# Feed-forward stage: down products two slices behind the gate and up products

## The chip, the cores and the metric

The kernel runs on one core of one Trainium2 chip. The metric is the device time of one execution in microseconds, as the median of the runs shown. A core has five engines that work beside each other and meet at semaphores: TensorE (PE, matrix products), VectorE (DVE), ScalarE (ACT), GpSimd (POOL) and SyncE (SP, which starts transfers).

## What is computed

Two transformer layers on a tensor of 2 x 2048 tokens with 256 channels: a recurrent attention and a mixture of experts, then a softmax attention and a feed-forward layer. The change concerns the last two steps: the projection of the attention's output with its residual and layer norm, and the feed-forward layer with its residual.

```python
def _L1_attn_ref(x, w_att_val, wv_w, wv_b, out_w, out_b):
    ...
    o = o.transpose(0, 2, 1, 3).reshape(b, t, e)
    return o @ out_w.T + out_b

def _L1_ffn_ref(x, w_gate, w_up, w_down):   # DIM 256, HIDDEN 768, weights scaled by 1/127
    ...
    gate = jnp.einsum('bsd,hd->bsh', x, wg)
    up = jnp.einsum('bsd,hd->bsh', x, wu)
    h = jax.nn.silu(gate) * up
    return jnp.einsum('bsh,dh->bsd', h, wd)
...
    x = x + _L1_attn_ref(_layernorm(x, axis=-1), ...)
    x = x + _L1_ffn_ref(_layernorm(x, axis=-1), ...)
```

## The kernel before

The kernel is a sequence of phases: `phase_a`, `phase_t`, `phase_d`, `phase_m`, `phase_e` (the softmax attention) and `phase_f`, in which everything here happens. The order of work on each engine is written out by hand, and every meeting point is a wait on a counting semaphore.

`phase_f` goes over the 4096 tokens in NG = 8 groups of GTOK = 512 tokens. `groups` runs `first` for group 0 and then `step(g, after)` for each group; `after` names the next group, whose projection and norm are done inside the step. The last group has no `after`. The hidden dimension of 768 is cut into HC = 6 slices of 128.

For slice m of a group:

- TensorE, `up(m)` (line 1819): 4 gate products into `psG[m % 2]` and 4 up products into `psU[m % 2]`, 512 columns each. The input rows `xh` are kept as a high and a low half, hence two products for each of two blocks of channels. It waits for `h_done`, until slice m-2 has been read from the same banks.
- ScalarE (line 1714): `sg` = Silu of `psG`.
- VectorE (line 1765): `hf` = `psU` times `sg`, which frees both banks (`h_done`).
- ScalarE (line 1719): `hp[.., 0]`, the high half of `hf`.
- VectorE (line 1769): `hp[.., 1]`, the low half (`hl_done`).
- TensorE, `down(m)` (line 1829): 8 products of 256 columns that add slice m to the group's sum `psY`. The stationary operand is `hp`, both halves.

`hf` and `hp` have two buffers each, picked by m % 2. After the last slice VectorE adds the residual (`yo`, line 1774), and SyncE stores the group's rows.

Woven into these slices are the steps for the next group: ScalarE gathers the attention output (`gather`, line 1687, after the high half of slice 0); TensorE transposes it (`turn_output`, line 1789 on `f_ot`), ScalarE keeps that (`keep`, line 1691, after the high half of slice 1), and TensorE projects it (`project`, line 1800). VectorE adds the residual and takes moments and the reciprocal root (line 1741 to `rstd`, after slice 2's low half). ScalarE normalizes (`norm`, line 1696, after the high half of slice 3), TensorE transposes the normed rows (`turn_normed`, line 1789 on `f_xn`), ScalarE rounds them (`round_high`, line 1703, after slice 5's Silu) and VectorE takes the low half (`round_low`, line 1755, before the low half of slice 5).

Of the kernel before, what the change touches and what calls it, by code (L numbers as in the profile page):

```python
# [5 lines left out]
P = 128  # L6
ALU = mybir.AluOpType
ACT = mybir.ActivationFunctionType
# [4 lines left out]
F32R = mybir.dt.float32r  # L13
# [9 lines left out]
GTOK = GT * P  # L23
# [12 lines left out]
HC = HID // P  # L36
# [1587 lines left out]
            turn_output(NH - 1, NH - 1)  # L1624


def phase_f(nc, T, W, out):

    X, ident, O2, wg, wu, wd = T["X"], T["ident"], T["O2"], T["wg"], T["wu"], T["wd"]
    with ExitStack() as c:
        sb = lambda n, s, dt=F32: c.enter_context(nc.sbuf_tensor("f_" + n, s, dt))
# [5 lines left out]
        st = sb("st", [P, GT, 6]); mv = sb("mv", [P, GT, 2])  # L1639
        ve = sb("ve", [P, GT]); ti = sb("ti", [P, GT], I32); tj = sb("tj", [P, GT], I32); tt = sb("tt", [P, GT])  # L1640
        rs = sb("rs", [P, GT]); nm = sb("nm", [P, GT])
        sg = sb("sg", [P, 2, GTOK]); hf = sb("hf", [P, 2, GTOK]); hp = sb("hp", [P, 2, 2, GTOK], F32R)
        yo = sb("yo", [P, GT, D])

        psT = ps("psT", [P, KC, GTOK]); psY = ps("psY", [P, GT, D])
# [6 lines left out]
        down_done = sem("down_done"); y_done = sem("y_done"); stored = sem("stored")  # L1652
        block = c.enter_context(nc.Block())
        GB = NG // B

        def groups(eng, first, step):


            o2 = lambda b, i: O2[:, b * H:(b + 1) * H, bass.ds(i * GT, GT), :]
            first(0, o2(0, 0))  # L1660
            for b in range(B):
                with eng.Fori(0, GB - 1) as i:
                    step(i + b * GB, (i + (b * GB + 1), o2(b, i + 1)))
                step(b * GB + GB - 1, ((b + 1) * GB, o2(b + 1, 0)) if b < B - 1 else None)

# [16 lines left out]
        @block.scalar  # L1682
        def _(act):
            a = nc.scalar

            def gather(g, o2):
                a.activation(ot[:].rearrange("p t (h e) -> p t h e", h=H), o2.rearrange("p h t e -> p t h e"), ACT.Copy).then_inc(gathered, 1)

            def keep(g):
                act.wait_ge(turned_o, g + 1)  # L1690
                a.activation(otT[:], psT[:], ACT.Copy).then_inc(kept_o, 1)

            def norm(g):
                act.wait_ge(stats, g + 1)
                for j in range(GT):
                    last = a.activation(xn[:, j], X[:, bass.ds(g * GT + j, 1)].rearrange("p a c -> p (a c)"), ACT.Identity,
                                        bias=nm[:, j:j + 1], scale=rs[:, j:j + 1])
                last.then_inc(normed, 1)

            def round_high(g):  # L1700

                act.wait_ge(turned, g + 1)
                a.activation(xh[:, 0], psT[:], ACT.Copy).then_inc(high, 1)  # L1703

            def first(g, o2):
                gather(g, o2)
                keep(g)
                norm(g)
                round_high(g)

            def step(g, after):
                for m in range(HC):
                    act.wait_ge(g_done, g * HC + (m + 1))
                    a.activation(sg[:, m % 2], psG[m % 2][:], ACT.Silu, scale=FSCALE).then_inc(silu_done, 1)  # L1714
                    if after and m == HC - 1:
                        round_high(after[0])
                    act.wait_ge(h_done, g * HC + (m + 3))
                    act.wait_ge(down_done, g * HC + (m + 1))
                    a.activation(hp[:, m % 2, 0], hf[:, m % 2], ACT.Copy).then_inc(hh_done, 1)  # L1719
                    if after and m == 0:  # L1720
                        gather(*after)
                    if after and m == 1:
                        keep(after[0])
                    if after and m == 3:
                        norm(after[0])

            groups(act, first, step)

        @block.vector
        def _(dve):  # L1730
            v = nc.vector
            ch = Chain(dve, chain)
            dve.sem_inc(stored, 16)
            dve.sem_inc(y_done, 1)
            dve.sem_inc(h_done, 2)

            def residual(g):
                xs = X[:, bass.ds(g * GT, GT)]
                dve.wait_ge(biased, g + 1)
                dve.wait_ge(projected, g + 1)  # L1740
                ch.link(v.tensor_tensor(xs, xs, psP, ALU.add))  # L1741
                for j in range(GT):
                    last = v.bn_stats(st[:, j], X[:, bass.ds(g * GT + j, 1)].rearrange("p a c -> p (a c)"))  # L1743
                return last

            def moments(g, after_stats):
                ch.link(after_stats)
                for j in range(GT):
                    last = v.bn_aggr(mv[:, j], st[:, j])
                ch.link(last)  # L1750
                rstd(v, ch, mv[:], ve[:], ti[:], tj[:], tt[:], rs[:], nm[:]).then_inc(stats, 1)

            def round_low(g):
                dve.wait_ge(high, g + 1)
                v.tensor_tensor(xh[:, 1], psT[:], xh[:, 0], ALU.subtract).then_inc(low, 1)  # L1755

            def first(g, o2):
                moments(g, residual(g))
                round_low(g)
                ch.clear()  # L1760

            def step(g, after):
                for m in range(HC):
                    dve.wait_ge(silu_done, g * HC + (m + 1))
                    v.tensor_tensor(hf[:, m % 2], psU[m % 2][:], sg[:, m % 2], ALU.mult).then_inc(h_done, 1)  # L1765
                    if after and m == HC - 1:
                        round_low(after[0])
                    dve.wait_ge(hh_done, g * HC + (m + 1))
                    v.tensor_tensor(hp[:, m % 2, 1], hf[:, m % 2], hp[:, m % 2, 0], ALU.subtract).then_inc(hl_done, 1)  # L1769
                    if after and m == 2:  # L1770
                        moments(after[0], residual(after[0]))
                dve.wait_ge(down_done, g * HC + (HC + 2))
                dve.wait_ge(stored, g * 16 + 16)
                v.scalar_tensor_tensor(yo[:].rearrange("p t c -> p (t c)"), psY[:].rearrange("p t c -> p (t c)"), FSCALE * FSCALE,
                                       X[:, bass.ds(g * GT, GT)].rearrange("p t c -> p (t c)"), ALU.mult, ALU.add).then_inc(y_done, 1)
                ch.clear()

            groups(dve, first, step)

        @block.tensor  # L1780
        def _(pe):
            t = nc.tensor
            pe.wait_ge(w_loaded, 32)
            pe.sem_inc(down_done, 2)

            def turn(src, signal):
                for k in range(KC):
# [15 lines left out]
            def turn_normed(g):  # L1803
                pe.wait_ge(normed, g + 1)
                turn(xn, turned)
# [6 lines left out]
            def step(g, after):  # L1812
                def up(m):
                    pe.wait_ge(h_done, g * HC + (m + 1))
                    for w, o in ((wg, psG[m % 2]), (wu, psU[m % 2])):
                        n = 0
                        for k in range(KC):
                            for part in range(2):
                                last = t.matmul(o[:], w[:, k, m * P:(m + 1) * P], xh[:, part, k], start=(n == 0), stop=(n == 2 * KC - 1))  # L1819
                                n += 1  # L1820
                    last.then_inc(g_done, 1)

                def down(m):
                    pe.wait_ge(hl_done, g * HC + (m + 1))
                    if m == 0:
                        pe.wait_ge(y_done, g + 1)
                    for j in range(GT):
                        for part in range(2):
                            last = t.matmul(psY[:, j], hp[:, m % 2, part, j * P:(j + 1) * P], wd[:, m],  # L1829
                                            start=(m == 0 and j % 2 == 0 and part == 0), stop=(m == HC - 1 and part == 1),  # L1830
                                            skip_group_check=True)
                    last.then_inc(down_done, 1)

                pe.wait_ge(low, g + 1)
                for m in range(HC):
                    up(m)
                    if after and m == HC - 1:
                        turn_normed(after[0])
                    if m >= 1:
                        down(m - 1)  # L1840
                    if after and m == 1:
                        turn_output(after[0])
                    if after and m == 2:
                        project(after[0])
                down(HC - 1)

            groups(pe, first, step)

# [73 lines left out]
```

## Time and profile before

| | us |
|---|---|
| median of 3 runs | 2877.37 |
| lowest, highest | 2873.51, 2880.83 |
| profiled execution, its time | 2869.79 |
| its span in the trace | 2867.6 |
| TensorE busy over the span | 2457.3 (86%) |
| VectorE busy | 2037.7 (71%) |
| ScalarE busy | 1438.4 (50%) |
| mean granted TensorE clock | 0.923 |

The trace holds the start and duration of each instruction and, ahead of an idle stretch, which engine's semaphore ended it. The granted clock is TensorE's, as a share of its full speed. Neighbouring instructions of one line are merged into one row. TensorE's matmuls overlap, so the duration of a merged row runs a little into the next row; the pitch from one row's start to the next says what a step costs. A row in the trace that shows line 1800 under `f_ow` covers the projection's 16 products.

### The profile page before, as it was taken

The page shows a single profiled execution, that of the slowest core. Times are in us where ns is not written, and L with a number is a line of the kernel's source. Part 1 is how long each engine was busy: PE and PEld are TensorE (multiplying, and loading weights), DVE is VectorE, ACT ScalarE, POOL GpSimd, SP SyncE. Part 2 cuts the span into 40 slices and gives each one's busy share as a digit, 9 for nine tenths or more (in the row PEclk, how much of TensorE's full clock was granted, in tenths as well). Part 3 has the DMA queues.
Part 4 walks back from the last instruction along what each step waited for, and adds up shares of the span by engine and source line. Part 5 has one row for each costly group of instructions (what it writes and reads, how often), then busy time and mean ns, then how long its engine had stood idle before and what let it go on. Part 6 is the DMA issues. An engine that isn't in the chain of part 4 may idle for free. (4 is left out here: it accounts for less than half of the span.)

```text
span 2867.6 us, 51041 instructions
## 1 busy us (share of the span) xinstructions
PE 2457.3 (86%) x17672; PEld 1141.7 (40%) x17672; DVE 2037.7 (71%) x3794; ACT 1438.4 (50%) x1819; POOL 318.0 (11%) x652
## 2 busy tenths in 40 slices
PE   4604578879999949999999999999999999995787
PEld 3503466646666612332332332323323233323666
DVE  6477323356565549998998998989989899943554
ACT  4501134333333212666666666666666666673443
POOL 2410034531222220000000000000000000002000
PEclk9756798889999966999999999999999999998999
DMA  3343655400212131001010101010101001000000
GB/s 127 118 118 89 187 152 145 118 16 4 70 37 74 37 99 48 24 23 32 16 31 17 30 16 31 16 31 16 31 17 31 22 25 31 16 5 6 15 22 22
DMA packets 128119, 140.97 MB, mean 49 GB/s; under 512 B 27504, under 2 KB 103664, under 8 KB 127216
## 3 DMA queue, kind: packets, MB, share of 16 engines
q1 hardware_dynamic: 127856, 137.56, 17.0%
q8 instruction: 154, 2.52, 0.4%
q14 instruction: 109, 0.89, 0.1%
HBM read 82.56 MB, written 54.53 MB: 48 GB/s over the span
## 5 line engine op out<-in xcount | busy, mean ns | idle before, releaser
L1443 DVE TENSOR_REDUCE e_mx<-e_psM 128x1 f32<-128x512 f32 x2048 | 1315.7, 686 | 136.3 <-PE e_psM L1555 129.1
L1530 ACT ACTIVATE e_Pt<-e_psS 128x1024 f32<-128x1024 f32 x1024 | 992.2, 1021 | 533.5 <-PE e_psS L1564 530.4
L1555 PE MATMUL e_psM<-e_XS,e_QS 96*128 96x512 bf16 x2048 | 725.2, 394 | 30.6 <-DMA e_XS<-xp 20.3
L1564 PE MATMUL e_psS<-e_QS,e_XS 128*128 128x512 bf16 x2048 | 611.1, 380 | 17.2 <-issue 15.5
L1575 PE MATMUL e_psO<-e_Pt,e_Vh 128*32 128x512 f32 x4096 | 549.8, 609 | 0.7 <-ACT e_Pt L1530 0.7
L1555 PEld LDWEIGHTS e_psM<-e_XS,e_QS 96*128 96x128 bf16 x2048 | 197.7, 97 | 671.3 <-DVE e_mx L1443 474.1
L1564 PEld LDWEIGHTS e_psS<-e_QS,e_XS 128*128 128x128 bf16 x2048 | 197.8, 99 | 219.5 <-ACT e_Pt L1530 28.3
L1505 POOL TENSOR_TENSOR e_M<-e_mneg,e_one 128x16 bf16<-128x16 f32 x32 | 7.1, 223 | 1453.1 <-DVE e_mneg L1448 1453.1
L1207 ACT ACTIVATE m_sg<-m_psG 128x512 f32<-128x512 f32 x64 | 38.2, 597 | 258.4 <-PE m_psG L1263 258.4
L1575 PEld LDWEIGHTS e_psO<-e_Pt,e_Vh 128*32 128x32 f32 x4096 | 80.8, 108 | 215.7 <-issue 214.1
L1068 DVE SCALAR_TENSOR_TENSOR X<-m_psY,m_wt,X 128x256 f32<-128x256 f32 x256 | 106.0, 476 | 47.0 <-PE m_psY L1271 47.0
L764 DVE COPY d_S<-d_psS 16x128 f32<-16x128 f32 x126 | 35.4, 281 | 133.1 <-PE d_psS L870 132.1
L1047 DVE TENSOR_TENSOR m_hh<-m_psU,m_sg 128x512 f32<-128x512 f32 x64 | 44.2, 690 | 112.2 <-PE m_psU L1263 106.6
L1263 PE MATMUL m_psG<-m_xnT,m_wg 128*128 128x512 f32 x256 | 123.3, 604 | 0.3 <-issue 0.3
L1271 PE MATMUL m_psY<-m_wd,m_hh 128*128 128x256 f32 x512 | 121.1, 379 | 2.3 <-DVE m_hh L1047 1.3
L1263 PE MATMUL m_psU<-m_xnT,m_wu 128*128 128x512 f32 x256 | 121.0, 595 | 0.0
L1271 PEld LDWEIGHTS m_psY<-m_wd,m_hh 128*128 128x128 f32 x512 | 97.1, 190 | 43.1 <-issue 31.1
L487 PE MATMUL t_psT<-ident,t_later 128*128 128x128 f32 x64 | 13.5, 346 | 100.2 <-DMA t_later<-tt 100.2
L1829 PE MATMUL f_psY<-wd,f_hp 128*128 128x256 f32 x384 | 57.4, 293 | 47.1 <-DVE f_hp L1769 47.1
L856 PE MATMUL d_psS<-d_S,d_whole 128*128 128x128 f32 x504 | 83.9, 317 | 0.0
L1263 PEld LDWEIGHTS m_psU<-m_xnT,m_wu 128*128 128x128 f32 x256 | 49.1, 192 | 62.1 <-issue 62.1
L856 PEld LDWEIGHTS d_psS<-d_S,d_whole 128*128 128x128 f32 x504 | 70.9, 217 | 6.6 <-issue 1.7
(233 smaller groups left out, 2307.6 us busy)
## 6 DMA issues: line engine op xcount, KB each, us to landing
e_QS<-qp SPq DMA_DIRECT2D x192, 64.0 KB, 2.5
e_XS<-xp SPq DMA_DIRECT2D x192, 64.0 KB, 2.5
kv<-a_vs SPq DMA_DIRECT2D x8, 1024.0 KB, 5.5
d_kn<-kv SPq DMA_DIRECT2D x32, 256.0 KB, 3.0
d_kg<-kv SPq DMA_DIRECT2D x64, 128.0 KB, 2.8
d_tbd<-tn SPq DMA_DIRECT2D x128, 64.0 KB, 2.2
vx<-m_vst SPq DMA_DIRECT2D x8, 1024.0 KB, 6.3
e_Vh<-vx SPq DMA_DIRECT2D x32, 256.0 KB, 2.7
```

The costliest lines, as they stand in the source:

```text
L856: last = t_.matmul(psS[:, b, q, 0:4 * d], whole[:], S[:, b, q], start=True, stop=False, skip_group_check=True)
L1047: v.tensor_tensor(hh[:, k % 2], psU[k % 2][:], sg[:, k % 2], ALU.mult).then_inc(h_done, 1)
L1068: v.scalar_tensor_tensor(xs, psY[:, j], wt[g % 2][:, j, e:e + 1], xs, ALU.mult, ALU.add).then_inc(y_used, 1)
L1207: a.activation(sg[:, k % 2], psG[k % 2][:], ACT.Silu).then_inc(silu_done, 1)
L1263: last = t.matmul(o[k % 2][:], w[:, kc, e], xnT[g % 2][:, kc], start=(kc == 0), stop=(kc == KC - 1))
L1271: last = t.matmul(psY[:, j], hh[:, k % 2, j * P:(j + 1) * P], wd[:, k % NE], start=True, stop=True)
L1443: v.reduce_max(mx[r % 2][:, t, q:q + 1], psM[place(t * NQC + q) % MB][:], AX.X).then_inc(max_used, 1)
L1530: a.activation(Pt[kt % 2][:, half * 2 * QC:(half + 1) * 2 * QC], psS[half][:].rearrange("p a c -> p (a c)"), ACT.Exp, scale=float(d) ** -0 ...
L1555: t_.matmul(psM[at % MB][:], QS[r % RING][0:KR, t * P:(t + 1) * P], XS[r % RING][0:KR, q * QC:(q + 1) * QC], start=True, stop=True).then_i ...
L1564: last = t_.matmul(psS[half][:, q], XS[r % RING][:, kt * P:(kt + 1) * P], QS[r % RING][:, q0:q0 + QC], start=True, stop=True)
L1575: last = t_.matmul(psO[32 * j:32 * j + 32], Vh[r % 2][:, kt], Pt[kt % 2][:, j * QC:(j + 1) * QC], start=(kt == 0), stop=(kt == KT - 1))
L1829: last = t.matmul(psY[:, j], hp[:, m % 2, part, j * P:(j + 1) * P], wd[:, m], start=(m == 0 and j % 2 == 0 and part == 0), stop=(m == HC - ...
```

## The change

TensorE does `down(m - 2)` after `up(m)` where it did `down(m - 1)`, and the last two down products follow the last slice together. `hf` and `hp` get three buffers, picked by m % 3. The semaphore `down_done`, which guards reuse of `hp`, starts at 3 in place of 2, and the wait ahead of the residual sum counts accordingly. Nothing else in the program differs; lines after the first edit move by 3 or 4.

```diff
@@ -1624,6 +1624,9 @@
...
+LAG = 2
+
@@ -1639,7 +1642,7 @@
...
         rs = sb("rs", [P, GT]); nm = sb("nm", [P, GT])
-        sg = sb("sg", [P, 2, GTOK]); hf = sb("hf", [P, 2, GTOK]); hp = sb("hp", [P, 2, 2, GTOK], F32R)
+        sg = sb("sg", [P, 2, GTOK]); hf = sb("hf", [P, LAG + 1, GTOK]); hp = sb("hp", [P, LAG + 1, 2, GTOK], F32R)
         yo = sb("yo", [P, GT, D])
@@ -1652,6 +1655,7 @@
...
         GB = NG // B
+        RH = LAG + 1
@@ -1716,7 +1720,7 @@
...
                     act.wait_ge(down_done, g * HC + (m + 1))
-                    a.activation(hp[:, m % 2, 0], hf[:, m % 2], ACT.Copy).then_inc(hh_done, 1)
+                    a.activation(hp[:, m % RH, 0], hf[:, m % RH], ACT.Copy).then_inc(hh_done, 1)
                     if after and m == 0:
@@ -1762,14 +1766,14 @@
...
                     dve.wait_ge(silu_done, g * HC + (m + 1))
-                    v.tensor_tensor(hf[:, m % 2], psU[m % 2][:], sg[:, m % 2], ALU.mult).then_inc(h_done, 1)
+                    v.tensor_tensor(hf[:, m % RH], psU[m % 2][:], sg[:, m % 2], ALU.mult).then_inc(h_done, 1)
                     if after and m == HC - 1:
...
                     dve.wait_ge(hh_done, g * HC + (m + 1))
-                    v.tensor_tensor(hp[:, m % 2, 1], hf[:, m % 2], hp[:, m % 2, 0], ALU.subtract).then_inc(hl_done, 1)
+                    v.tensor_tensor(hp[:, m % RH, 1], hf[:, m % RH], hp[:, m % RH, 0], ALU.subtract).then_inc(hl_done, 1)
                     if after and m == 2:
                         moments(after[0], residual(after[0]))
-                dve.wait_ge(down_done, g * HC + (HC + 2))
+                dve.wait_ge(down_done, g * HC + (HC + RH))
                 dve.wait_ge(stored, g * 16 + 16)
@@ -1781,7 +1785,7 @@
...
             pe.wait_ge(w_loaded, 32)
-            pe.sem_inc(down_done, 2)
+            pe.sem_inc(down_done, RH)
@@ -1826,7 +1830,7 @@
...
                         for part in range(2):
-                            last = t.matmul(psY[:, j], hp[:, m % 2, part, j * P:(j + 1) * P], wd[:, m],
+                            last = t.matmul(psY[:, j], hp[:, m % RH, part, j * P:(j + 1) * P], wd[:, m],
                                             start=(m == 0 and j % 2 == 0 and part == 0), stop=(m == HC - 1 and part == 1),
@@ -1836,13 +1840,14 @@
...
                         turn_normed(after[0])
-                    if m >= 1:
-                        down(m - 1)
+                    if m >= LAG:
+                        down(m - LAG)
                     if after and m == 1:
...
                         project(after[0])
-                down(HC - 1)
+                for m in range(HC - LAG, HC):
+                    down(m)
```

How this moves TensorE's work is seen in the order of its instructions. The first place is the start of a group in the loop of `phase_f`. Before (`f_psG` and `f_psU` are the gate and up products of a slice, `f_psY` its down product, `f_psT` with `f_ot` the transposes of the attention output):

```order
L1819 MATMUL f_psG<-f_xh,wg 128x512 x4
L1819 MATMUL f_psU<-f_xh,wu 128x512 x4
L1829 MATMUL f_psY<-wd,f_hp 128x256 x8
L1793 REGISTER_ALU
L1789 MATMUL f_psT<-ident,f_ot 128x128 x8
L1814 REGISTER_ALU
L1819 MATMUL f_psG<-f_xh,wg 128x512 x4
L1819 MATMUL f_psU<-f_xh,wu 128x512 x4
L1829 MATMUL f_psY<-wd,f_hp 128x256 x8
L1800 MATMUL f_psT<-f_ow,f_otT 128x256 x8
```

The same place of the changed kernel, from slice 1's gate products to the projection (`f_ow`):

```order
L1823 MATMUL f_psG<-f_xh,wg 128x512 x4
L1823 MATMUL f_psU<-f_xh,wu 128x512 x4
L1797 REGISTER_ALU
L1793 MATMUL f_psT<-ident,f_ot 128x128 x8
L1818 REGISTER_ALU
L1823 MATMUL f_psG<-f_xh,wg 128x512 x4
L1823 MATMUL f_psU<-f_xh,wu 128x512 x4
L1833 MATMUL f_psY<-wd,f_hp 128x256 x8
L1804 MATMUL f_psT<-f_ow,f_otT 128x256 x8
```

The down product between slice 1 and the transposes is gone, and one down product stands ahead of the projection in place of two.

The second place is the end of a group, from slice 4's gate products to the loop's end (`f_xn` are the normed rows of the next group). Before:

```order
L1819 MATMUL f_psG<-f_xh,wg 128x512 x4
L1819 MATMUL f_psU<-f_xh,wu 128x512 x4
L1829 MATMUL f_psY<-wd,f_hp 128x256 x8
L1814 REGISTER_ALU
L1819 MATMUL f_psG<-f_xh,wg 128x512 x4
L1819 MATMUL f_psU<-f_xh,wu 128x512 x4
L1789 MATMUL f_psT<-ident,f_xn 128x128 x8
L1829 MATMUL f_psY<-wd,f_hp 128x256 x16
L1662 REGISTER_ALU
```

And now:

```order
L1823 MATMUL f_psG<-f_xh,wg 128x512 x4
L1823 MATMUL f_psU<-f_xh,wu 128x512 x4
L1833 MATMUL f_psY<-wd,f_hp 128x256 x8
L1818 REGISTER_ALU
L1823 MATMUL f_psG<-f_xh,wg 128x512 x4
L1823 MATMUL f_psU<-f_xh,wu 128x512 x4
L1793 MATMUL f_psT<-ident,f_xn 128x128 x8
L1833 MATMUL f_psY<-wd,f_hp 128x256 x24
L1666 REGISTER_ALU
```

The rows read alike up to the last product: the down product between slices 4 and 5 is slice 2's now and was slice 3's, and behind the transposes stand three down products (24 matmuls) where two stood.

## Rows read from the trace of the kernel before

**Rows 1.** Timeline of TensorE, group 0: start, duration, instruction, count, idle time before

```profile
2628.41 2.07 PE L1819 MATMUL f_psG<-f_xh,wg 128*128 128x512 f32 x4 [2.45 <-DVE f_xh L1755]
...
2634.77 1.21 PE L1829 MATMUL f_psY<-wd,f_hp 128*128 128x256 f32 x8 [0.97 <-DVE f_hp L1769]
...
2659.54 1.20 PE L1829 MATMUL f_psY<-wd,f_hp 128*128 128x256 f32 x8 [2.03 <-DVE f_hp L1769]
```

**Rows 2.** By stretch, groups 4 and 5: length, PE, PEld, DVE, ACT, POOL busy, clock, DMA

```profile
2752.10:2781.10 29.00, 22.77 (x131) 19.24 (x130) 15.66 (x36) 12.00 (x19) 0.00 (x0) 1.00 0.05 19
2781.10:2811.70 30.60, 24.21 (x131) 20.66 (x130) 15.73 (x36) 11.99 (x19) 0.00 (x0) 0.94 0.05 17
```

**Rows 3.** Waits from 2628.4 us on: total, times, longest

```profile
PE f_psY L1829 <- DVE f_hp L1769: 47.1, 23, 3.4
```

**Rows 4.** Timeline of group 4: start, duration, instruction, idle time before it

```profile
2752.18 1.09 PE L1819 MATMUL f_psG<-f_xh,wg 128*128 128x512 f32 x4
...
2755.58 0.63 ACT L1719 ACTIVATE f_hp<-f_hf 128x512 fp32r<-128x512 f32 x1 [0.76 <-DVE f_hf L1765]
2756.12 1.04 ACT L1687 ACTIVATE f_ot<-O 128x1024 f32 x1
...
2756.99 1.21 PE L1829 MATMUL f_psY<-wd,f_hp 128*128 128x256 f32 x8 [0.99 <-DVE f_hp L1769]
...
2758.04 1.03 PE L1789 MATMUL f_psT<-ident,f_ot 128*128 128x128 f32 x8
...
2759.11 1.03 ACT L1691 ACTIVATE f_otT<-f_psT 128x1024 f32<-128x1024 f32 x1
...
2761.70 3.62 PE L1800 MATMUL f_psT<-f_ow,f_otT 128*128 128x256 f32 x16
...
2764.97 1.28 PE L1819 MATMUL f_psG<-f_xh,wg 128*128 128x512 f32 x4
2765.56 1.22 DVE L1741 TENSOR_TENSOR X<-X,f_psT 128x1024 f32 x1 [1.89 <-PE f_psT L1800]
...
2771.16 0.69 DVE L1765 TENSOR_TENSOR f_hf<-f_psU,f_sg 128x512 f32<-128x512 f32 x1
...
2772.42 2.06 ACT L1696 ACTIVATE f_xn<-X,f_nm,f_rs 128x256 f32 x4
...
2773.29 1.19 PE L1829 MATMUL f_psY<-wd,f_hp 128*128 128x256 f32 x8 [3.38 <-DVE f_hp L1769]
...
2775.72 0.63 ACT L1719 ACTIVATE f_hp<-f_hf 128x512 fp32r<-128x512 f32 x1 [0.76 <-DVE f_hf L1765]
...
2777.24 1.03 ACT L1703 ACTIVATE f_xh<-f_psT 128x1024 fp32r<-128x1024 f32 x1 [0.28 <-PE f_psT L1789]
...
2779.44 0.68 DVE L1769 TENSOR_TENSOR f_hp<-f_hf,f_hp 128x512 fp32r<-128x512 f32 x1
2780.17 1.20 PE L1829 MATMUL f_psY<-wd,f_hp 128*128 128x256 f32 x8 [1.86 <-DVE f_hp L1769]
2781.20 1.09 PE L1819 MATMUL f_psG<-f_xh,wg 128*128 128x512 f32 x4
```

**Rows 5.** Busy time and clock: slice 5 of group 1; after group 0's last wait

```profile
2682.70:2686.00 3.30, 3.30 (x10) 2.47 (x9) 1.38 (x2) 1.27 (x3) 0.00 (x0) 0.51 0.00 0
...
2659.50:2664.00 4.50, 4.46 (x24) 3.85 (x24) 1.92 (x2) 0.63 (x2) 0.00 (x0) 1.00 0.13 45
```

**Rows 6.** Timeline of TensorE, the last group

```profile
2842.35 1.09 PE L1819 MATMUL f_psG<-f_xh,wg 128*128 128x512 f32 x4
...
2848.19 1.09 PE L1819 MATMUL f_psG<-f_xh,wg 128*128 128x512 f32 x4
...
2850.03 1.11 PE L1829 MATMUL f_psY<-wd,f_hp 128*128 128x256 f32 x8
2850.97 1.09 PE L1819 MATMUL f_psG<-f_xh,wg 128*128 128x512 f32 x4
...
2861.61 1.20 PE L1829 MATMUL f_psY<-wd,f_hp 128*128 128x256 f32 x8 [1.58 <-DVE f_hp L1769]
```

## The prediction

> **What bounds the kernel now.** I read the busy times by stretch first, to see which part the change can reach. The feed-forward stage runs from 2628.41 us [rows 1] to the end, in eight groups of 512 tokens. Groups with a successor take 30.6 us, one of them 29.0 [rows 2]. TensorE is busy for 23 or 24 us of such a group, VectorE for 16 and ScalarE for 12. No engine is full, so the stage is bound by waits between engines.
>
> Then the table of waits: TensorE's only large wait in the stage is that of the down products (line 1829) for VectorE's low halves (line 1769), 47.1 us in 23 pieces [rows 3]. The timeline of group 4 shows where they lie. I count its times from 2752.18, the start of slice 0's gate products [rows 4]:
> - down(0) starts at 4.81 after 0.99 idle;
> - down(3) starts at 21.11 after 3.38 idle;
> - down(5) starts at 27.99 after 1.86 idle, and the next group begins at 29.02.
>
> The middle one is not a wait for slice 3's own arithmetic. VectorE begins the next group's residual sum at 13.38 and goes on with its moments and reciprocal root, and slice 3's product hf stands behind them, at 18.98. This chain hangs on the projection, which TensorE starts at 9.52.
>
> [...]
>
> **What the change removes, adds and moves.** Instructions and their sizes stay. TensorE's order inside a group becomes up0, up1, transposes of the attention output, up2, down0, projection, up3, down1, up4, down2, up5, transposes of the normed rows, down3, down4, down5. The orders of ScalarE, VectorE, GpSimd and SyncE stay. I redo one group, with the durations of group 4.
>
> Prices first. One slice's gate and up products take 1.84 (2848.19 to 2850.03), a down product 0.94 (to 2850.97) when it didn't wait [rows 6]; after a wait it takes 1.05 (4.81 to 5.86 in group 4), and I charge the other groups of matmuls 0.1 for a wait too. From the end of an up slice to the earliest start of its down product lie 4.81 - 1.84 = 2.97 us of sigmoid product, hf, high half and low half [rows 4].
>
> The start of a group: up0 and up1 end at 3.68. Down(0) no longer stands there. The transposes do, and they need ScalarE's gather, which runs from 3.94 to 4.98 [rows 4]. Before, the wait for slice 0's low half covered that; now TensorE waits for the gather itself, until 5.05, so of down(0)'s wait only the 1.05 of its own work goes from this place and 0.24 of waiting is added. Transposes, one up slice and one down product took 9.52 - 5.86 = 3.66 before the projection; they take that again, and 0.08 for the wait: the projection starts at 8.79 instead of 9.52. Its input, kept by ScalarE from 6.93 to 7.96, is there. What this is worth is 0.73.
>
> The middle: VectorE starts the residual sum 3.86 after the projection, at 12.65, and hf of slice 3 follows 5.60 later, at 18.25 (it was 18.98) [rows 4]. TensorE needs 3.27 for the projection (to 12.06), then up3, down1, up4 and down2, 2 x 1.84 + 2 x 0.94, and some 0.2 for the switch from the projection: 17.8. Here the change adds a wait at a new place: up5 may not write its banks before hf of slice 3 has read them, at 18.25 + 0.69 = 18.94, so TensorE is idle from 17.8 to 19.0. Before it was idle from 17.6 to 21.1. Queued behind it are the transposes of the normed rows. They need ScalarE's normalization, which starts 1.26 after hf of slice 3 and lasts 2.06 (to 21.57); up5 ends at 20.9, so that is another 0.7.
>
> The end: ScalarE's high half of slice 4 comes 4.56 after hf of slice 3, since it stands behind the normalization and slice 4's Silu: 22.81 [rows 4]. Before, slice 5's Silu waited for TensorE's up5; now up5 is done by 20.9, and the Silu follows directly, 0.54 later (as the gather follows a high half: 3.40, 3.94), and the rounding of the next group's rows another 0.54 later, at 23.89 (the transposes, done by 22.6, are no longer late). From that rounding to slice 5's low half lie 2.20, to down(5) another 0.73: 26.82. TensorE does down3 until 23.4, waits for slice 4's low half until 24.2, does down4, and waits 1.6 for slice 5's. The next group starts at 26.82 + 1.03 = 27.85.
>
> So the period is 27.85 where a full-clock group had 29.02: 1.17 a group, no more. Idle time is cut into five waits of 1.37, 1.2, 0.7, 0.8 and 1.6 instead of three. The second term is the clock: the 3.4 us idle stretch is gone, and the longest left, 1.6, is shorter than those of 1.86 and 2.03 after which TensorE kept 1.00 [rows 1, 4, 5]. I take it that no low stretch is left. Nothing in the trace shows five shorter waits in a row, so this term has both ends: all gone, or a low stretch in each of seven groups at 1.55 each. That price is a row too: group 0 starts at the low clock and reaches its first down product after 6.36 us instead of 4.81 [rows 1].
>
> The last group has no successor and no such chain: up0 to up2 end at 5.52, then come down0, up3, down1, up4, down2, up5 (to 13.9) and down3, down4 under the chain of slice 5; down5 starts at 13.9 + 2.97 = 16.85. It started at 2861.61 - 2842.35 = 19.26 [rows 6]. Gain 2.4.
>
> **The sum.** Seven groups took 2842.35 - 2628.41 = 213.94. They will take 7 x 27.85, and 1.55 for the cold start: 196.50. That is 17.4 less (8.2 by the order, 9.2 by the clock). With 2.4 for the last group it is 19.8. The profiled execution of 2869.8 becomes 2850.0. It ran 7.6 faster than the median of the three timed ones, 2877.4, which becomes 2857.6. The third buffers add no instruction, and no transfer or queue is touched: the store of a group's rows comes once a group as before.
>
> [...] The 3.38 idle repeats at the same place in all seven groups [rows 3, 4]. [...]
>
> **Rivals.**
> - *The clock falls anyway.* The last 9 us of a group keep four waits, 4.3 us together, where two made 5.2. For it: nowhere in the trace of before do so many pauses follow one another. Against it: a wait of about 2.0 after two pieces of work never lowered the clock in seven groups. Three to seven groups lose 1.55 each; with seven it is 2857.6 + 10.9 = 2868.5.
> - *The waits only move.* If the gather came 0.8 later than it does (ScalarE being busy elsewhere), the projection would not be earlier, hf of slice 3 neither, and with low stretches as before only the last group would gain: 2875. Against it: ScalarE's order is unchanged and it idles before slice 0's Silu, so nothing delays the gather.
> [...]
>
> **How the numbers follow.** The forecast, with low clock in at most two groups, 0.75; three to seven, 0.15; only moved, 0.06; slower, 0.04. The likeliest time is 2857.6. The three timed runs lie 3.9 below and 3.5 above their median, and each of my hand-overs may be off by 0.1, about 1 us over seven groups: 2853 at the low end. At the high end two low groups and the scatter give 2864, and the range goes on to most of the first rival, 2868. About 0.3% (8.6 us) is what a measurement can tell from no change: over that, faster 0.84 (the forecast and the better part of the first rival), within it 0.12, slower 0.04.
>
> **What would show it.** In the trace of after: groups of about 27.9 at a granted clock of 1.00; the table of waits with the gate products (line 1823) waiting for VectorE's hf, some 1.2 a group, and the transposes (line 1793) for ScalarE's gather and normalization; the projection 8.8 after a group's start and hf of slice 3 at 18.25; down(5) the largest wait left, at 1.4 to 1.6. Periods near 29.4 with mean clocks of 0.94 would be the first rival. A projection at 9.5 or later would break the order term.

## The result, and the profile after

| | before | changed |
|---|---|---|
| median, us | 2874.12 (6 runs) | 2852.84 (6 runs) |
| lowest, highest | 2868.37, 2880.83 | 2850.38, 2855.09 |
| ratio to before | 1 | 0.9925, interval 0.9912 to 0.9939 |
| profiled execution | 2869.79 | 2855.09 |
| mean granted TensorE clock in it | 0.923 | 0.921 |
| feed-forward stage, first gate product to last residual sum | 234.43 | 215.14 |

The changed kernel is faster by 0.75%: 21.6 us of 2874.1, by the interval 17.5 to 25.3. All medians and ratios, here and below, are taken from fast executions alone; one of the six of e5 took 5523.6 us and is left out. In the two traces the stage is 19.3 us shorter. Everything else is the same work in both; that the two profiled executions differ by 14.7 and not by 19.3 comes from where the stage starts, 2633.02 instead of 2628.41 [rows 1]. More on that below.

Busy time by stretch of the changed kernel, groups 2 and 4 to 6 and then the last one; the columns are those of [rows 2]:

```profile
2690.00:2717.80 27.80, 23.15 (x131) 19.43 (x130) 15.65 (x36) 11.74 (x19) 0.00 (x0) 1.00 0.05 19
...
2745.30:2773.10 27.80, 23.15 (x131) 19.43 (x130) 15.64 (x36) 11.74 (x19) 0.00 (x0) 1.00 0.06 19
2773.10:2801.40 28.30, 23.63 (x130) 19.91 (x129) 15.65 (x36) 11.73 (x19) 0.00 (x0) 0.98 0.05 19
2801.40:2830.10 28.70, 24.09 (x130) 20.08 (x129) 15.65 (x36) 11.74 (x19) 0.00 (x0) 0.96 0.05 18
2830.10:2848.00 17.90, 16.98 (x98) 14.75 (x97) 9.34 (x13) 7.16 (x12) 0.00 (x0) 1.00 0.09 30
```

A group takes 27.74 us at a granted clock of 1.00 (2690.09 to 2717.83, below), where it took 29.02 at 1.00 [rows 4] and some 30.6 at 0.94 [rows 2]. One low-clock stretch is left. It lies across the border of groups 5 and 6, and costs 28.34 + 28.70 - 2 x 27.73 = 1.58 us.

The timeline of group 2, where [rows 4] showed group 4 of before:

```profile
2690.09 1.09 PE L1823 MATMUL f_psG<-f_xh,wg 128*128 128x512 f32 x4
...
2694.03 1.04 ACT L1691 ACTIVATE f_ot<-O 128x1024 f32 x1
...
2695.12 1.09 PE L1793 MATMUL f_psT<-ident,f_ot 128*128 128x128 f32 x8 [1.21 <-ACT f_ot L1691]
...
2698.84 3.62 PE L1804 MATMUL f_psT<-f_ow,f_otT 128*128 128x256 f32 x16
...
2702.69 1.22 DVE L1745 TENSOR_TENSOR X<-X,f_psT 128x1024 f32 x1 [1.89 <-PE f_psT L1804]
...
2708.29 0.69 DVE L1769 TENSOR_TENSOR f_hf<-f_psU,f_sg 128x512 f32<-128x512 f32 x1
...
2709.04 1.19 PE L1823 MATMUL f_psG<-f_xh,wg 128*128 128x512 f32 x4 [1.05 <-DVE f_hf L1769]
2709.55 2.06 ACT L1700 ACTIVATE f_xn<-X,f_nm,f_rs 128x256 f32 x4
...
2711.67 1.09 PE L1793 MATMUL f_psT<-ident,f_xn 128*128 128x128 f32 x8 [0.52 <-ACT f_xn L1700]
...
2712.85 0.63 ACT L1723 ACTIVATE f_hp<-f_hf 128x512 fp32r<-128x512 f32 x1 [0.76 <-DVE f_hf L1769]
2713.39 0.58 ACT L1718 ACTIVATE f_sg<-f_psG 128x512 f32<-128x512 f32 x1
...
2713.87 1.01 ACT L1707 ACTIVATE f_xh<-f_psT 128x1024 fp32r<-128x1024 f32 x1
...
2714.27 1.21 PE L1833 MATMUL f_psY<-wd,f_hp 128*128 128x256 f32 x8 [0.56 <-DVE f_hp L1773]
...
2716.79 1.20 PE L1833 MATMUL f_psY<-wd,f_hp 128*128 128x256 f32 x8 [1.32 <-DVE f_hp L1773]
2717.83 0.40 PE L1823 MATMUL f_psG<-f_xh,wg 128*128 128x512 f32 x1
```

The wait ahead of down(3), 3.21 to 3.38 in the seven groups of before, is gone, and TensorE's idle time stands in five pieces: 1.21 ahead of the transposes of the attention output, 1.05 ahead of up5, 0.52, 0.56 and 1.32. Counted from the group's start, the projection begins at 8.75, hf of slice 3 at 18.20, down(5) at 26.70. ScalarE runs high half, Silu and rounding back to back at the end (2712.85, 2713.39, 2713.87); before, its rounding waited 0.28 for TensorE's transposes [rows 4].

Of the 1.28 by which a group is shorter, 0.78 are there when VectorE starts hf of slice 3 (18.20 for 18.98), since the projection starts 0.77 earlier. The other 0.50 come at the end, where ScalarE's rounding no longer waits for transposes that stand behind down(3) and up5: it starts 23.78 after the group's start, where it was 25.06.

From the table of waits, where [rows 3] had 47.1 us in one line (total, times, longest), from 2633 us on:

```profile
PE f_psY L1833 <- DVE f_hp L1773: 14.1, 15, 1.3
PE f_psT L1793 <- ACT f_ot L1691: 8.4, 7, 1.2
PE f_psG L1823 <- DVE f_hf L1769: 7.1, 7, 1.1
```

The second and the third line are the waits that the change puts at new places. With the seven of 0.52 ahead of the transposes of the normed rows it is some 33 us of waiting in all, where it was 47.

The low stretch, in TensorE's timeline at the end of group 5, and the granted clock in it:

```profile
2799.82 1.84 PE L1833 MATMUL f_psY<-wd,f_hp 128*128 128x256 f32 x8 [1.33 <-DVE f_hp L1773]
2801.46 1.91 PE L1823 MATMUL f_psG<-f_xh,wg 128*128 128x512 f32 x4
```

```profile
2799.80:2802.70 2.90, 2.88 (x11) 2.63 (x12) 0.78 (x1) 0.00 (x0) 0.00 (x0) 0.56 0.00 0
```

The row shows a granted 0.56; read by the microsecond, the clock is 0.56 from 2800 on, 0.50 from 2801 to 2803 and 0.73 up to 2804. Down(5) takes 1.84 there, where it took 1.20 in group 2. The stretch began after a wait of 1.33, and after the same wait (1.32 or 1.33) the other six groups kept their clock.

### The profile page after: what moved, and what is told of

Same layout as the page of the kernel before. It is cut to its first block and busy times, and to the rows that moved or that the text cites. A ratio compares the mean times of both kernels' runs of the same rounds, so it can differ in the third digit from the quotient of the medians.

```text
span 2852.9 us, 51041 instructions
## 1 busy us (share of the span) xinstructions
PE 2458.4 (86%) x17672; PEld 1142.2 (40%) x17672; DVE 2038.1 (71%) x3794; ACT 1436.5 (50%) x1819; POOL 317.8 (11%) x652
## 5 line engine op out<-in xcount | busy, mean ns | idle before, releaser
L1555 PE MATMUL e_psM<-e_XS,e_QS 96*128 96x512 bf16 x2048 | 725.1, 393 | 30.6 <-DMA e_XS<-xp 20.2
L806 ACT ACTIVATE d_S<-d_psS 16x128 f32<-16x128 f32 x126 | 33.8, 269 | 79.5 <-PE d_psS L870 78.8
```

What stands on the lines that cost most here:

```text
L1555: t_.matmul(psM[at % MB][:], QS[r % RING][0:KR, t * P:(t + 1) * P], XS[r % RING][0:KR, q * QC:(q + 1) * QC], start=True, stop=True).then_i ...
```

## The experiments

Two questions were open. Is it the order of TensorE's work, by way of the projection, that sets a group's length? And is the clock worth the 9 us that the forecast gave it, and what makes it fall? "Stage" below is the time from the first gate product to the last residual sum in the profiled execution; "low" counts the groups of seven with a low-clock stretch in it or at its end. Read in steps of 0.1 us, before has six of them, 3.4 or 3.5 us each at a granted 0.50 (the first from 2652.0 to 2655.5), and the changed kernel one of 3.4 (2800.1 to 2803.5). The low clock of slice 5 in [rows 5] is part of one. Ratios and their intervals are those against before on the same chip, where its median was 2874.5 (e1 to e4), 2874.1 (e5 to e8) and 2872.4 (e9, e10); they differ from the quotient of the medians by up to 0.0011. A group at full clock is the length of a group with a successor that shows no low stretch; group 3 is left out there, since it comes out 0.1 to 0.3 shorter than the others.

| | median | ratio to before (interval) | stage | group at full clock | low |
|---|---|---|---|---|---|
| before | 2874.1 | | 234.43 | 29.02 | 6 |
| changed | 2852.8 | 0.9925 (0.9912 to 0.9939) | 215.14 | 27.74 | 1 |
| e1 buffers only | 2874.2 | 1.0004 (0.9988 to 1.0020) | 237.08 | | 7 |
| e2 one wait filled | 2870.0 | 0.9988 (0.9973 to 1.0003) | 234.17 | | 6 |
| e5 both waits filled | 2866.1 | 0.9963 (0.9950 to 0.9977) | 224.93 | 29.00 | 0 |
| e3 projection first | 2848.7 | 0.9918 (0.9892 to 0.9944) | 210.80 | 26.90 | 2 |
| e4 lag of three | 2843.4 | 0.9899 (0.9871 to 0.9927) | 206.87 | 26.90 | 0 |
| e9 gather ahead | 2845.0 | 0.9894 (0.9872 to 0.9917) | 211.55 | none; 26.3 worked out | 5 |
| e11 the same again | 2849.8, one run | | 208.62 | 26.30 | 3 |
| e6 root after slice 3 | 2843.2 | 0.9891 (0.9874 to 0.9907) | 205.16 | 26.30 | 1 |
| e7 root, lag of three | 2832.6 | 0.9861 (0.9844 to 0.9877) | 197.00 | 25.48 | 0 |
| e10 all together | 2826.2 | 0.9834 (0.9816 to 0.9851) | 186.64 | 23.93 | 0 |
| e8 changed again | 2855.5 | 0.9938 (0.9917 to 0.9958) | 215.10 | 27.73 | 1 |

### Buffers without the order (e1)

```diff
-                    if m >= LAG:
-                        down(m - LAG)
+                    if m >= 1:
+                        down(m - 1)
...
-                for m in range(HC - LAG, HC):
-                    down(m)
+                down(HC - 1)
```

> Three buffers for hf and hp, but the down products one slice behind, as before. Theory (the order of TensorE's work is the whole effect; no wait for a free buffer was ever the last one): the same as before, within 0.1%, groups of 29.0 or 30.6 us, the wait of 3.4 us ahead of down(3) unchanged. Rival (two buffers were too few): the 3.4 us wait shrinks and at least 5 us of the 21 come back.

Measured: no difference, ratio 1.0004 (0.9988 to 1.0020). TensorE's timeline, group 1:

```profile
2687.51 1.19 PE L1833 MATMUL f_psY<-wd,f_hp 128*128 128x256 f32 x8 [3.37 <-DVE f_hp L1773]
2688.54 1.54 PE L1823 MATMUL f_psG<-f_xh,wg 128*128 128x512 f32 x4
```

The wait ahead of down(3) is 3.37 as before, with the slow products behind it. A third buffer alone brings nothing; it only allows the new order.

### The clock: one wait filled, then both (e2, e5)

To the kernel before, transposes of the unit matrix that nobody reads were added, first ahead of down(3) alone, then ahead of down(5) too. VectorE signals once it has read psT.

```diff
+            def fill(g, n):
+                pe.wait_ge(psp_read, g + 1)
+                for i in range(n):
+                    t.transpose(psT[:, i // 4 % 2, i % 4 * P:(i % 4 + 1) * P], ident[:], ident[:])
...
+                    if after and m == 4:
+                        fill(after[0], 28)
                     if m >= 1:
                         down(m - 1)
```

> The kernel before, with 28 transposes of the unit matrix into the idle bank of psT between slice 4's up products and down(3), that is in the wait of 3.4 us; nothing reads them. Theory (9.2 of the 19.8 us forecast come from the TensorE clock that no longer falls after that wait): all seven groups take 29.0 us at a granted clock of 1.00, and the kernel is 9 us faster than before, at about 2865. Rival (slice 5's products are slow for another reason, such as other engines' access to the same memory): no gain, groups of 30.6 remain. Either way the fill must stay shorter than the wait: 28 x 0.1 us = 2.8 us.

Measured: a ratio of 0.9988, 3.5 us, with an interval that reaches no change, and a stage of 234.17, as before. The theory missed: groups still take 29.9 to 30.6, near what the rival said, but not for the rival's reason. The row of group 0's end and that of slice 5's products show why, in the busy time by stretch (2659.2 to 2662.5 are group 0's down(5) and the next up0, 2653.1 to 2656.0 its slice 5's products):

```profile
2659.20:2662.50 3.30, 3.30 (x14) 2.82 (x15) 1.23 (x1) 0.00 (x0) 0.00 (x0) 0.61 0.00 0
2653.10:2656.00 2.90, 2.90 (x20) 2.35 (x18) 1.47 (x3) 1.93 (x4) 0.00 (x0) 1.00 0.00 0
```

Slice 5 now runs at 1.00, but the clock falls at the group's end instead, in six of seven groups, after a wait of 1.85 to 1.87. In before no group had lost it at that place, where the wait is 1.86 to 2.06. Hence the second filling:

```diff
+            def fill_end(g, n):
+                pe.wait_ge(h_done, g * HC + (HC + 1))
+                for i in range(n):
+                    t.transpose(psG[0][:, i % 4 * P:(i % 4 + 1) * P], ident[:], ident[:])
...
+                if after:
+                    fill_end(g, 15)
                 down(HC - 1)
```

> The kernel before with both long waits of a group filled: 28 transposes of the unit matrix ahead of down(3), as in e2_before_filled, and 15 more ahead of down(5), into psG[0], whose values have been read; nothing reads them. In e2 the low clock left slice 5 and came back after the wait of 1.86 us in six of seven groups. Theory (the clock falls from what both waits leave idle together; neither alone decides): now 29.0 us in all seven groups at a granted clock of 1.00, 9 us less than before, 2865. Rival (a low stretch comes once a group whatever stands in the waits, or transposes do not keep the clock up): 30.6 us remain, no gain.

Measured: all seven groups take 29.0 us at 1.00, two of them here, and TensorE's timeline of a group's end shows the fillings (lines 1812 and 1817) and what is left of the waits:

```profile
2670.80:2699.80 29.00, 27.46 (x174) 23.96 (x172) 15.66 (x36) 13.28 (x20) 0.00 (x0) 1.00 0.05 18
2786.60:2815.60 29.00, 27.47 (x173) 23.96 (x172) 15.67 (x36) 12.00 (x19) 0.00 (x0) 1.00 0.05 18
```

```profile
2688.34 3.22 PE L1812 MATMUL f_psT<-ident 128*128 128x128 f32 x28
2691.88 1.19 PE L1841 MATMUL f_psY<-wd,f_hp 128*128 128x256 f32 x8 [0.32 <-DVE f_hp L1771]
...
2696.75 1.80 PE L1817 MATMUL f_psG<-ident 128*128 128x128 f32 x15
2698.77 1.19 PE L1841 MATMUL f_psY<-wd,f_hp 128*128 128x256 f32 x8 [0.23 <-DVE f_hp L1771]
```

The stage is 224.93, that is 9.5 less than before, and the ratio 0.9963 is 10.6 us (6.6 to 14.4). With the low stretches gone and the order of its work kept, before is 9.5 us shorter: that is what the low clock costs it; the forecast had 9.2. The longest wait doesn't decide alone; filling the wait ahead of down(5) alone was not tried.

### The chain from the projection (e3, e4, e9)

Three ways of starting the projection earlier in the changed kernel. e3 moves it ahead of down(0):

```diff
+                    if after and m == 2:
+                        project(after[0])
                     if m >= LAG:
                         down(m - LAG)
...
-                    if after and m == 2:
-                        project(after[0])
```

> The changed kernel with one step moved: the projection ahead of down(0) in place of behind it. Theory (at full clock the period hangs on when the projection starts, by way of VectorE's residual, moments and hf of slice 3): projection at 8.0 instead of 8.75 after a group's start, period 27.0 instead of 27.74, 7 x 0.75 = 5.2 us less than the changed kernel, about 2847.5. Rival (the period is set by the number of TensorE's waits or by ScalarE): no gain.

Measured: a group takes 26.90 at full clock, 0.84 less (group 3 takes 26.75 for 27.56), with two low stretches. The stage is 4.3 shorter, or 5.9 with the one further low stretch taken out, where 5.2 was expected. In TensorE's timeline of the group from 2713.70 the projection (line 1804) starts at 7.82, 0.93 earlier:

```profile
2718.73 1.09 PE L1793 MATMUL f_psT<-ident,f_ot 128*128 128x128 f32 x8 [1.21 <-ACT f_ot L1691]
2721.52 3.72 PE L1804 MATMUL f_psT<-f_ow,f_otT 128*128 128x256 f32 x16
...
2739.42 0.86 PE L1833 MATMUL f_psY<-wd,f_hp 128*128 128x256 f32 x5 [1.32 <-DVE f_hp L1773]
```

The last wait of the group is 1.32 as in the changed kernel: the end of the group has moved up as a whole. The median, 2848.7, is near the 2847.5 expected, but its interval is wide.

e4 has a lag of three and four buffers:

```diff
-LAG = 2
+LAG = 3
```

> The changed kernel with a lag of three slices and four buffers. Theory: what counts is again that the projection starts at 8.0, since only two up slices and the transposes stand ahead; period 27.0 as with the projection moved alone, the waits for the low halves smaller and the wait for hf of slice 3 the same; the last group gains another 0.9 us. 6 us less than the changed kernel, about 2847. Rival (more lag hides more): the waits at a group's end go too, period 25.5 or less, 2837. Other rival (four down products at the end push out the next group): slower than the changed kernel.

Measured: the group again takes 26.90 (25.5 or less by the rival of more hiding). The stage is 8.3 shorter than the changed kernel's: 7 x 0.84 from the groups, 1.6 from the one low stretch that is gone, 0.9 from the last group. More lag doesn't shorten a group beyond what the earlier projection does. In TensorE's timeline of the group from 2657.54, the wait ahead of up5 is still there:

```profile
2675.65 1.20 PE L1823 MATMUL f_psG<-f_xh,wg 128*128 128x512 f32 x4 [1.04 <-DVE f_hf L1769]
```

In e3 the trace shows no wait at that place, and a group takes the same 26.90. So this wait does not set the length, which fits a chain that runs through VectorE's work.

e9 takes away the wait that the change put ahead of the transposes:

```diff
             def step(g, after):
+                if after:
+                    gather(*after)
                 for m in range(HC):
...
-                    if after and m == 0:
-                        gather(*after)
```

> The changed kernel with ScalarE's gather of the next group's attention output ahead of slice 0's Silu, where ScalarE idles, in place of behind slice 0's high half. This takes away the wait of 1.2 us that the change put ahead of the transposes. Theory (each microsecond by which the projection starts earlier is a microsecond of the period): projection 1.4 us earlier, at 7.35 after a group's start, period 26.3 instead of 27.74, 7 x 1.4 = 10 us less than the changed kernel, about 2843. Rival (the wait is only handed on to the wait ahead of up5): period unchanged.

Measured: the projection starts 7.3 after the start of a group that begins at the full clock (7.35 expected). No group of e9 is at full clock from end to end; group 6 starts down(5) at 25.25, and with 1.03 for it would take the 26.3 of the theory. But the stage is only 3.6 shorter where 10 were expected, since five of seven groups end at the low clock, and the median is 2845.0 (2843 expected). So e9 was profiled once more:

> e9_gather_ahead once more, for one profile: in e9 five of seven groups ended with a low-clock stretch, in the changed kernel with the same waits at a group's end (0.52, 0.56, 1.32) only one. Theory (how many groups fall depends on how the group's length falls against something that goes on by itself, so it differs between executions and kernels with the same waits): another count, or the same count in other groups, and a stage that is 1.5 us longer for each. Rival (it follows from the kernel's order alone): the same five groups, 0, 1, 3, 4 and 6.

Measured: groups 1 and 2, at full clock, take 26.30. There are three low stretches, at the ends of groups 3, 4 and 6, and a stage 2.93 shorter than e9's, 1.5 for each of the two that are missing. The ends of group 1 in e9 and in e11, from TensorE's timelines:

```profile
2687.75 2.07 PE L1833 MATMUL f_psY<-wd,f_hp 128*128 128x256 f32 x8 [1.35 <-DVE f_hp L1773]
```

```profile
2687.84 1.20 PE L1833 MATMUL f_psY<-wd,f_hp 128*128 128x256 f32 x8 [1.34 <-DVE f_hp L1773]
```

The same product of the same kernel after the same wait takes 2.07 us in one execution and 1.20 in the other. The order of a kernel does not fix in which of its groups the clock falls. The groups 3, 4 and 6 are low in both, so the rival isn't excluded for part of them; what does choose the group was not settled.

### Cutting the chain (e6, e7, e10)

If the chain through VectorE's moments and root delays hf of slice 3, then hf of slice 3 can go ahead of the root. In e6 VectorE stops after the moments (`aggregate`) and does the root behind hf of slice 3, ScalarE normalizes behind the Silu of slice 4, and TensorE does down(3) ahead of `turn_normed`:

```diff
-                        moments(after[0], residual(after[0]))
+                        ch.link(residual(after[0]))
+                        aggregate()
...
+                    if after and m == 3:
+                        root(after[0])
...
+                    if after and m == 4:
+                        norm(after[0])
...
-                    if after and m == HC - 1:
-                        turn_normed(after[0])
                     if m >= LAG:
                         down(m - LAG)
+                    if after and m == HC - 1:
+                        turn_normed(after[0])
```

> The changed kernel with the chain of the next group's norm cut in two: VectorE does hf of slice 3 between the moments and the reciprocal root, ScalarE does Silu of slice 4 ahead of the normalization, TensorE does down(3) ahead of the transposes of the normed rows. Theory (the period is the chain projection, moments, root, hf of slice 3, normalization, Silu of slice 4, high half, end): the wait ahead of up5 goes, period 26.1 instead of 27.74, 7 x 1.6 = 11 us less than the changed kernel, about 2841. Rival (the end of a group, from up5 on, has its own length and sets the period): at most 0.3 a group.

Measured: 26.30 a group (26.1 expected), and a stage 10.0 shorter than the changed kernel's, with one low stretch as there, at the end of group 0. The wait ahead of up5 is gone. The rival (an end with a length of its own) allowed 0.3 a group; it was 1.43. A whole group of e6 by stretch:

```profile
2688.80:2715.10 26.30, 22.89 (x131) 19.28 (x130) 15.43 (x36) 11.77 (x19) 0.00 (x0) 1.00 0.06 20
```

e7 is e6 with `LAG = 3`:

> e6_root_after_slice3 with a lag of three and four buffers. Theory: projection 0.75 earlier too, period 25.4, and the last group 0.9 shorter: 7 x 2.35 + 0.9 = 17 us less than the changed kernel, about 2835. Rival: with the wait ahead of up5 gone, the earlier projection brings nothing, and it is 2840.

Measured: 25.48 a group, no low stretch, and a median of 2832.6 (2835 expected). By stretch:

```profile
2654.50:2680.00 25.50, 22.64 (x131) 19.31 (x130) 15.44 (x36) 13.06 (x20) 0.00 (x0) 1.00 0.06 21
```

e10 adds the early gather, and ScalarE's copy of the transposes right behind the Silu of slice 1:

```diff
+                if after:
+                    gather(*after)
...
+                    if after and m == 1:
+                        keep(after[0])
                     if after and m == 4:
                         norm(after[0])
```

> e7_root_lag3 with the gather ahead of slice 0's Silu and ScalarE's copy of the transposes right behind slice 1's Silu. Theory: projection at 6.4 in place of 8.0, period 23.9 in place of 25.5, 7 x 1.6 = 11 us less than e7, about 2821. Rival (TensorE's own work, some 22 us a group, and the waits at the end now set the period): 25 or more, 2829.

Measured: 23.93 a group, which is the expectation to 0.1, no low stretch, and 2826.2 (2821 expected): a ratio of 0.9834 to before, where the change itself has 0.9925. Against e7 the ratio fell by 0.0027, some 8 us, where the stage is 10.4 shorter; the ratios' intervals (0.9844 to 0.9877 and 0.9816 to 0.9851) leave room for that. This version beats both kernels. A group of it by stretch:

```profile
2662.50:2686.50 24.00, 22.39 (x131) 19.57 (x131) 15.34 (x36) 14.49 (x22) 0.00 (x0) 1.00 0.06 22
```

TensorE is busy for 22.4 of 24.0 us. Of the five waits two are left, 0.52 and 1.1.

### The changed kernel again (e8)

> The changed kernel again, on the chip of these runs, since the median of before moved from 2877.4 to 2874.1 and 2874.5 as runs were added. Theory: ratio to before 0.9925 as measured, stage length 213.9 us to the last down product plus or minus one low-clock stretch of 1.6; what differs between executions lies ahead of 2630 us.

Measured: a stage of 215.10, as at first (215.14), and a ratio of 0.9938. Both intervals hold 0.9925. The one low stretch lies at the end of group 5 again. So the order of a kernel may still have a part in where it falls, as with groups 3, 4 and 6 of e9 and e11.

## Why the prediction was right or wrong

**The bound and its place: right.** The waits and not an engine bound the stage. e1 shows that it was order and not room, e3, e4, e6 and e9 that a group's length follows the projection and VectorE's chain. The rival that the waits only move did not come: the gather started at 3.94 after the group's start, as forecast.

**The redone group: starts right to 0.12 us, waits too long.** Forecast and trace, from the group's start: projection 8.79 and 8.75, hf of slice 3 18.25 and 18.20, down(5) 26.82 and 26.70, next group 27.85 and 27.74. The five waits stood where they were put, but each was shorter than forecast: 1.21, 1.05, 0.52, 0.56 and 1.32 for 1.37, 1.2, 0.7, 0.8 and 1.6. Some 0.15 of each is the way of counting: the forecast took the end of a piece of work from the pitch, and the trace counts idle time from the modelled end, which lies that much later (the row of up0's up products: 0.91 from its start to the next row's, 1.07 long). The last group's down(5) came 16.77 after its start (16.85 forecast).

**The order term: 10.6 forecast, 11.4 measured.** A group became 1.28 shorter, not 1.17. With the clock out of it, the old order takes 224.93 (e5) and the new one 215.14 - 1.58 = 213.56.

**The clock term: 9.2 forecast, 7.9 measured, and its reason was wrong.** That the size came so near was in part luck. The step "the 3.4 us idle stretch is gone, and the longest left, 1.6, is shorter than those of 1.86 and 2.03 after which TensorE kept 1.00" doesn't hold. The size: by [rows 1, 4, 6] the six low stretches of before cost 213.94 - 7 x 29.02 - 1.55 = 9.25, e5 puts the whole loss of before at 9.5, and the changed kernel keeps one stretch of 1.6. But a single wait's length doesn't decide. In e2 the clock fell after the wait of 1.86 as soon as the other wait was filled; in the changed kernel, in e9 and in e11 it fell after the same 1.33 in one, five and three of seven groups. The rival that the clock falls anyway was nearer than its 0.15 said: e9 has the same waits at a group's end as the changed kernel, and five of its seven groups lost the clock. What does decide was not settled.

**The time itself: 2857.6 forecast, 2852.8 measured, 0.2 below the low end of the range.** The stage's saving was 19.3 in the traces where the sum had 19.8; it is not the cause. The step that failed is the one from the profiled execution to the median: "It ran 7.6 faster than the median of the three timed ones, 2877.4, which becomes 2857.6", and the low end built on these three runs. With three more runs the median of before is 2874.1, and 2874.5 over 21 in the next comparison. The same sum on it gives 2854.3, 1.5 above what was measured. So the term that was mis-sized is the starting level: 2877.4 for 2874.1, 3.3 of the 4.8 by which the forecast was too long. The other 1.5 lie within the interval of the saving, 17.5 to 25.3. The low end allowed 3.9 for the runs and 1 for the sum, which is 2852.7; it was set at 2853, and so the miss of 0.2 hangs on that rounding as well. The saving itself, 19.8, lies well inside its interval.

**Slower, given 0.04,** did not come about: behind group 0's cold start each of the two traces of the changed kernel has a single low stretch, 3.4 us at the end of group 5, and at the other six ends TensorE keeps a granted 1.00 from up5 to the next up1.

## What to carry to other kernels

When a wait repeats once an iteration, follow it back to the work that stands ahead of its releaser in that engine's queue; here it was another step's chain, and what counts is how early that chain is fed and what is queued behind it. Redo one iteration by hand from the trace before changing a lag: here the starts came out to 0.12 us, and the hand schedule also names the next moves (e10 took twice the gain of the change). Price the saving as a difference, and take the starting level from more than three runs when half a per cent decides.

## What the runs showed of the hardware

The low clock moves. Filling the longest wait of a group moved the low stretch to the next wait (a granted 1.00 over slice 5's products and 0.61 from down(5) on, in group 0 of e2) and left the stage as long as before (234.17 against 234.43); filling both freed it (224.93). And the same kernel had five low groups in one execution and three in the next, 1.5 us each. In e9 the waits of a group are 1.04, 0.52 or 0.53, 0.56 and 1.32 to 1.35 us, and five of seven groups have a low stretch; the changed kernel has 1.21, 1.05, 0.52, 0.56 and 1.32 or 1.33, and one.

Executions differ ahead of the stage. In the 13 traces the first expert product stands at 601.4 to 613.6 us, though no kernel differs ahead of it, and from there to the feed-forward stage it is 2022 to 2030. The first range, 12 us, is over half of what the change saves. Before and e5 (602.6 and 613.6) both take 2026 from there on (to 2628.4 and to 2640.2). The rows of the expert products' tile, before and e5 (min, median and longest ns, first and last start):

```profile
L1263 PE MATMUL m_psG<-m_xnT,m_wg x256: 592/592/1193, 602.6 to 1002.4; 128*128 128x512 f32 x128
```

```profile
L1263 PE MATMUL m_psG<-m_xnT,m_wg x256: 592/592/1193, 613.6 to 1013.6; 128*128 128x512 f32 x128
```

The recurrence before it (first product of its state at 349.9 and 350.8) accounts for 10 of these 11 us. What in it varies was not looked into.
